# Attention front: value turns, value cleaning and row maxima interleaved chunk by chunk, and one subtraction moved within its step

**Trace summary.** One profiled execution on the slowest core, in us unless ns is written; L12 is line 12 of the kernel. 1 busy time (PEld: TensorE's weight loads), 2 busy tenths in 40 slices (PEclk: granted clock), 3 DMA queues, 4 the chain that ended last, 5 costly groups with the idle time before them and its releaser, 6 DMA issues. The chain is left out here.

```text
span 1768.1 us, 29420 instructions
## 1 busy us (share of the span) xinstructions
PE 1556.9 (88%) x11136; PEld 853.0 (48%) x11136; DVE 1352.4 (76%) x1876; ACT 1193.9 (68%) x2314; POOL 625.8 (35%) x510
## 2 busy tenths in 40 slices
PE   6799999996689886798987999999966799999998
PEld 4122222222457663576751333333325688887886
DVE  4899999991677546775448899999915599999996
ACT  4368888885377743677542787878753577778775
POOL 2710000000477541776322222222213255555554
PEclk9689999998699987999996999999987899999999
DMA  2320010001011100111004211110011111111111
GB/s 76 107 90 20 24 32 19 1 1 51 19 34 29 36 21 18 31 29 34 4 8 122 87 27 24 24 23 5 5 34 46 37 48 48 43 49 43 47 44 54
DMA packets 68284, 66.05 MB, mean 37 GB/s; under 512 B 40840, under 2 KB 44296, under 8 KB 67632
## 3 DMA queue, kind: packets, MB, share of 16 engines
q1 hardware_dynamic: 67504, 61.94, 13.1%
q10 hardware_dynamic: 576, 2.16, 0.3%
q0 software_dynamic: 64, 0.07, 0.0%
HBM read 40.85 MB, written 14.81 MB: 31 GB/s over the span
## 5 line engine op out<-in xcount | busy, mean ns | idle before, releaser
L927 ACT ACTIVATE att_probs<-psum 128x512 f32<-128x512 f32 x1024 | 532.3, 603 | 147.9 <-PE psum L835 145.4
L938 DVE TENSOR_REDUCE att_neg_max<-psum 128x1 f32<-128x1024 f32 x512 | 600.9, 1219 | 36.4 <-PE psum L803 32.3
L803 PE MATMUL psum<-att_k_op,att_q_op 48*128 48x512 bf16 x1024 | 343.5, 406 | 16.5 <-DVE att_neg_max L938 10.7
L835 PE MATMUL psum<-att_q_op,att_k_op 50*128 50x512 bf16 x1024 | 314.7, 387 | 24.8 <-ACT att_probs L927 24.6
L2034 ACT ACTIVATE moe_hidden<-psum,moe_b 128x512 f32<-128x512 f32 x256 | 167.4, 690 | 83.4 <-PE psum L76 83.2
L835 PEld LDWEIGHTS psum<-att_q_op,att_k_op 50*128 50x128 bf16 x1024 | 78.1, 94 | 273.0 <-ACT att_probs L927 218.7
L69 DVE TENSOR_TENSOR moe_hidden_low<-moe_hidden,moe_hidden_high 128x512 fp32r<-128x512 f32 x192 | 202.4, 1102 | 5.4 <-ACT moe_hidden_high L2040 5.3
L853 PE MATMUL psum<-att_probs,att_v 128*32 128x512 f32 (+2 forms) x1664 | 203.7, 559 | 2.9 <-ACT att_sums L913 2.8
L1021 POOL TENSOR_TENSOR att_diag<-att_probs,att_triangle 128x512 f32<-128x512 f32 x64 | 81.1, 1268 | 272.9 <-PE psum L856 172.6
L2095 POOL TENSOR_TENSOR moe_hidden_low<-moe_hidden,moe_hidden_high 128x512 fp32r<-128x512 f32 x64 | 94.1, 1470 | 168.7 <-ACT moe_hidden_high L2040 168.7
L803 PEld LDWEIGHTS psum<-att_k_op,att_q_op 48*128 48x128 bf16 x1024 | 74.2, 95 | 128.3 <-DVE att_neg_max L938 107.7
(11 more groups left out here) (254 smaller groups left out, 2853.2 us busy)
## 6 DMA issues: line engine op xcount, KB each, us to landing
moe_spread_weights<-gate_rows SPq DMA_DIRECT2D x64, 256.0 KB, 3.1
wl_v_shift<-wl_v SPq DMA_DIRECT2D x62, 128.0 KB, 2.2
att_q_op<-qk_parts SPq DMA_DIRECT2D x32, 192.0 KB, 3.2
att_k_op<-qk_parts SPq DMA_DIRECT2D x32, 192.0 KB, 4.3
qk_parts<-att_hi SPq DMA_DIRECT2D x12, 256.0 KB, 4.0
qk_parts<-att_hi SPq DMA_DIRECT2D x12, 192.0 KB, 2.9
att_q_op<-att_neg_rows SPq DMA_DIRECT2D x128, 2.0 KB
qk_parts<-att_mid SPq DMA_DIRECT2D x8, 256.0 KB, 3.2
```

What stands on the lines that cost most here:

```text
L803: mm = pe.matmul(buf[:, half * CHUNK:(half + 1) * CHUNK], q_op[it % RING][at_rows(p, MAX_ROW), j, t * P:(t + 1) * P], k_op[it % RING][at_r ...
L835: pe.matmul(st_bank[e % 3], k_op[it % RING][at_rows(p, MAX_ROW + 2), j, t * P:(t + 1) * P], q_op[it % RING][at_rows(p, MAX_ROW + 2), j, ha ...
L927: act.activation(probs[:, g % PB, h, :], st_bank[e % 3], ACT.Exp, scale=scale).then_inc(exp_done, 1)
L938: dve.tensor_reduce(neg[:, t, 2 * p + j:2 * p + j + 1], ring[e % 2], AX.X, ALU.max, negate=True).then_inc(ring_free, 1)
```

**Starting point.**

| what | value |
|---|---|
| time before, median of 3 | 1769.84 us (1769.32 to 1770.55) |
| profiled execution, own time | 1769.84 us |
| profiled execution, span | 1768.1 us |
| PE (TensorE matmul) busy | 1556.9 us, 88% |
| DVE (VectorE) busy | 1352.4 us, 76% |
| ACT (ScalarE) busy | 1193.9 us, 68% |
| POOL (GpSimd) busy | 625.8 us, 35% |
| granted TensorE clock, 936 to 944 us | 0.61 of full |
| granted TensorE clock, 944 to 971 us | 0.50 of full |
| granted TensorE clock, 1200 to 1300 us | 1.00 of full |

**Reference program.**

```python
h = _layernorm(x, axis=-1) * (1 + ca) + sa
x = x + ga * _L0_attn_ref(h, ...)      # block 0
...
# _L0_attn_ref
q = jax.nn.elu(q) + 1.0
k = jax.nn.elu(k) + 1.0
q = _apply_rope(q, sin, cos)
k = _apply_rope(k, sin, cos)
attn = jnp.einsum('bhnd,bhmd->bhnm', q, k) * scale
attn = jax.nn.softmax(attn, axis=-1)
attn_out = jnp.einsum('bhnm,bhmd->bhnd', attn, v)
...
# _L1_attn_ref
q = embedded @ Wq.T + bq
k = embedded @ Wk.T + bk
v = embedded @ Wv.T + bv
...
p = jax.nn.softmax(qk, axis=-1)
v = jnp.where(jnp.isnan(v), 0.0, v)
p = p * mask
z = jnp.einsum('bhqk,bhkd->bhqd', p, v)
```

**Change tried.** In each step of the front, VectorE's subtraction of the first part (L609) moves from the first to the last place. On TensorE, the turn of value chunk c is followed by two maxima of the lead, for each of the four chunks (before: turns 0 and 1, two maxima, turns 2 and 3, the rest). On VectorE, the cleaning of chunk c is followed by the same two maxima (before: all four cleanings, then all maxima). Both attentions are built by this code; the cleaning exists in the causal one alone.

```diff
--- before.py
+++ after.py
@@ -603,11 +603,6 @@
 
     def step_on_dve(self, dve, t):
         k, val = self.k, self.val
-        s = self.at(t, 4 if self.rotary else 1)
-        if s is not None:
-            dve.wait_ge(self.hi_done, s + 1)
-            dve.tensor_tensor(val[:, s, :], val[:, s, :], self.of(self.part[0], s), ALU.subtract)\
-               .then_inc(self.rest1, 1)
         s = self.at(t, 0)
         if self.rotary and s is not None:
             dve.wait_ge(self.exped, s + 1)
@@ -627,6 +622,11 @@
             dve.wait_ge(self.cosined, s + 1)
             dve.tensor_tensor(val[:, s, :], self.bank[2], self.sin[:, self.pos(s)], ALU.mult)\
                .then_inc(self.swap_drained, 1)
+        s = self.at(t, 4 if self.rotary else 1)
+        if s is not None:
+            dve.wait_ge(self.hi_done, s + 1)
+            dve.tensor_tensor(val[:, s, :], val[:, s, :], self.of(self.part[0], s), ALU.subtract)\
+               .then_inc(self.rest1, 1)
 
     def clean_values(self, dve, c):
         if not self.rotary:
@@ -881,12 +881,10 @@
             proj.norm_on_pe(pe)
             for t in range(2, proj.LAST):
                 proj.step_on_pe(pe, t)
-            proj.turn_values(pe, 0)
-            proj.turn_values(pe, 1)
-            lead(first[0:2])
-            proj.turn_values(pe, 2)
-            proj.turn_values(pe, 3)
-            lead(first[2:])
+            for c in range(CHUNKS):
+                proj.turn_values(pe, c)
+                lead(first[2 * c:2 * c + 2])
+            lead(first[2 * CHUNKS:])
             proj.scores_may_begin(pe)
             pe.wait_ge(operands.ones_set, 16 * 2 * RING)
             for g in range(LAST):
@@ -977,7 +975,8 @@
                     dve.wait_ge(neg_cleared, 1)
             for c in range(CHUNKS):
                 proj.clean_values(dve, c)
-            work(order)
+                work(first[2 * c:2 * c + 2])
+            work(order[2 * CHUNKS:])
 
         @block.gpsimd
         def _(pool):
```

**After the run.** The kernel now needs 0.66% more time.

The changed kernel takes 1781.5 us (median of 4 runs, 1779.31 to 1783.44) against 1769.58 us (median of 4 runs, 1765.88 to 1770.55): a ratio of 1.0066, 95% interval 1.0045 to 1.0087. It is slower, by 11.9 us between the medians. Two more executions of the changed kernel are on record outside these four, the profiled one at 1784.86 us and one at 1777.33 us; the median of all six is the same 1781.5 us. The profiled one is the slowest of the six, so its trace shows more loss than the median.

A forecast was written before the change was run, and what follows sets the result against it. VectorE was taken to set the pace in the two fronts preceding attention, with TensorE nearly full in the loops behind. 1769.84 + 8.9 (causal) + 0.1 (rotary) = 1778.8 us, range 1775.0 to 1783.0.

The forecast's parts named there:

- The first maximum waits for the operands and cleanings are paid later: Causal front: VectorE, after cleaning chunk 0, idles 4.0 us for the first score; three other cleanings (5.6 us) come between maxima.
- Each later cleaning is followed by turn and scores: Causal front: behind each cleaning VectorE waits for four transposes (1.1 us) and two matmuls (0.5): 1.6 us, three times, 4.9 us.
- The loop passes the delay on undiminished: Score loop behind each front: TensorE is nearly full, so a later start of the row maxima arrives at the end undiminished.
- The rotary front nets out near zero: Rotary front: maxima one turn earlier, -0.5 us; subtraction moved last, +0.2 us in each of three steps, +0.6; sum +0.1 us.
- The strongest way to the other side: Loop start set by transfers that don't move: the 8.9 us vanish, the rotary front's earlier turn alone is left, 1769.3 us.

**Why the prediction was right, and where its terms were short.**

The main cause first. The change made the kernel 11.9 us slower (1769.58 to 1781.5 us) because in the causal front VectorE, the engine that sets the pace there, cleans value chunks between row maxima instead of ahead of them. That has two costs. It stands idle 4.95 us while the operands of the first scores are still in flight, a time that three cleanings filled before; and behind each of the three later cleanings it stands idle 2.17 us while TensorE turns the cleaned chunk and only then computes the next scores. With the causal attention alone changed the kernel took 1781.19 us against 1769.39. With all cleanings put back ahead of the maxima, everything else changed, it took 1771.0 us, not distinguishable from before (ratio 0.9992 to 1.0017). With the turns behind the scores, so that only the first idle time is left (4.89 us), it took 1775.95 us, 3.7 to 8.3 us above before.

- *The first maximum waits for the operands and cleanings are paid later: forecast 4.0 us.* Right mechanism, measured 4.95 us with the whole change, 4.60 with the causal part alone and 4.89 with the turns moved. Short for two reasons: the forecast gave the first scores 0.6 us (from 941.86 to about 942.5), and VectorE started 945.91 - 944.84 = 1.07 us behind the first score matmul; and from the load's issue to the first score took 5.93 us instead of the 5.35 before (5.4 to 5.9 in the other runs).
- *Each later cleaning is followed by turn and scores: forecast 1.6 us, three times.* Right mechanism, measured 2.17 us each. The four transposes were sized right (950.22 to 951.27, 1.05 us); the scores were not. A row of before gathers four score matmuls in 1.04 us, and the prediction gave the two of one maximum half of it, 0.5 us. But the four are two maxima at once: in the kernel the even and the odd maximum of a pair use different rows of TensorE's array (from row 0 and from row 64), and each of the four took 0.61 to 0.63 us, all within 1.04 us. The two of one maximum alone took as long (1.03 us for a row of x2 at the same granted clock of 0.50), and VectorE waited from 951.27 to 952.34, 1.07 us. This is the term of the sum that was mis-sized most: 3 x 2.17 = 6.5 us instead of 4.9 is 1.6 of the 2.6 us by which the causal cost (8.9 us forecast, 11.46 measured in the trace) was missed, and the total was missed by about as much (1778.8 forecast, 1781.5 measured).
- *The loop passes the delay on undiminished.* Right: the start of the causal loop and its last exponential were both 13.8 us later in the profiled execution.
- *The rotary front nets out near zero: forecast +0.6 us for the subtraction, -0.5 for the earlier turn.* Right in kind: a step took 4.58 us instead of 4.43, and the first maximum came at 69.20 us instead of 69.44. Not foreseen was that the turns between the maxima hold VectorE up there too (one idle time of 0.78 us ahead of the maximum at 76.94 us), so that the loop's first exponential came 0.6 us later (96.2 and 95.6 us). By TensorE's first turn of the attention's output this had shrunk to 0.1 us (427.49 and 427.40 us). With the rotary part alone the kernel took 1769.78 us against 1769.39 (ratio 0.9996 to 1.0019).
- *Why the long waits of the rotary step cost so little.* ScalarE waited 2.29 us per step for the moved subtraction, VectorE 1.92 us for ScalarE, and a step grew by 0.15 us only. Before, VectorE's feature and cosine product ran while GpSimd worked and took 1.70 and 1.64 us; after, in part behind it, 0.88 and 0.68 us. The time moved from slow instructions into waiting. The Trainium skill, page "SBUF — State Buffer", section "Who interferes with whom", has it that a VectorE instruction with two SBUF inputs contends with a GpSimd instruction that reads SBUF; the durations of this trace (1.70 against 0.88 us for the same feature) agree.
- *The strongest way to the other side, a loop whose start is set by transfers that don't move.* Didn't happen: counted from the first cleaning the loop started 11.45 us later, and the new idle times of VectorE sum to 4.95 + 3 x 2.17 = 11.46 us.

Two in-order queues explain the gap of 2.17 us: VectorE can't reduce before it has cleaned, and TensorE doesn't score before it has turned what was cleaned, though no maximum needs a cleaned value and no score a turned one. The timelines here agree (with the turns written behind the scores, the same work ran without the gap); the Trainium skill, page "PSUM — Partial Sum Buffer", section "Engine vs sequencer instructions", states it for both: strict FIFO on VectorE, and matmuls that start in program order on TensorE.

What stays open: the profiled execution of the whole change had lost another 2.4 us by 906 us and 1.2 us behind the attention, in stages that the change doesn't touch. The rotary edits by themselves don't fix the 2.4 us: the same program showed such a shift in some profiles and not in another. At TensorE's first turn of the rotary attention's output all six profiles lie within 0.4 us (427.20 to 427.60), so the shift comes behind it; the granted clock between 450 and 480 us was anything from 0.50 to 0.70. At the first cleaning of the causal front the two kernels with the old rotary front stand at 935.94 and 935.44 us. Three kernels are one and the same program up to there (the whole change, the rotary part alone, and the whole change with all cleanings ahead), and they stand at 938.33, 938.17 and 935.36 us, 3.0 us apart and on both sides of the old ones. What made the difference one profile per kernel can't say; the timed runs with the rotary part alone bound what that part costs at -0.7 to +3.4 us.

**What to carry to other kernels.**

Work that needs nothing of a transfer belongs ahead of the first instruction that waits for it: here the cleaning of three chunks filled the flight of the operands, and behind that wait VectorE stood idle 4.95 us for it. When two engines' programs are interleaved piece by piece, look for a chain that goes A, B, B, A within one piece; writing B's independent work (the scores) ahead of its dependent work (the turn) removed three gaps of 2.17 us. Size such a gap at the clock granted in that stretch, and before halving a row look whether its instructions ran one after the other or side by side.

**What the runs showed of the hardware that was not expected.**

- Score matmuls of 512 columns on 48 rows each: four of them, two per half of TensorE's rows, took as long as two on one half. At a granted clock of 0.50 a row of four took 1.04 us and a row of two 1.03 us, at 1.00 they took 0.61 and 0.60 us. So the second maximum on the other half cost no extra time, and half of the duration of such a trace row is not what half of its matmuls take.
- The same VectorE feature instruction, 128x512 from two SBUF inputs, took 1.70 us beside a GpSimd add and 0.69 to 0.88 us where it ran mostly alone, and the cosine product 1.64 and 0.68 us. An order that looks worse by its waits (VectorE idle 7.8 us for ScalarE's relu over four steps between 40 and 55 us, 1.0 us before) lost only 0.15 us per step.
